# New instruction orders on three engines in the recurrence stage of a four-layer mixer kernel

## The edit

Blocks 0 to 9 of the loop now go through one function with the same order. TensorE does the first third of the next block's down product at the end of a pass, the modulated product and the turn of the third layer's output ahead of the fourth recurrence step, the logits behind the second step, and the turn of the states at the end. ScalarE does the first gate ahead of the four roundings of rows (three, the state, then the fourth), turns the rounded rows behind the second gate, does the roundings of `round_o` two blocks ahead for two of the three parts, spreads the casts of the weights, and does `keep_states` last in a pass. VectorE splits `modulate` and `demodulate` in two each, puts the update of x ahead of the fourth step, and does `pick_steps(0)` behind the second step and `give_slots(0)` behind the third. The semaphore `ot_done` becomes one for each of the three parts.

```diff
 # TensorE
+            def down2(i, c):
+                if c == 0:
+                    need(pe, x2T_done, i)
+                    pe.wait_ge(o_first_done, i + 1)
+                else:
+                    pe.wait_ge(o_rest_done, 2 * i + c)
+                pe.matmul(GV[0][:, :], l1_down[:, c, :], oq[:, c, :], start=(c == 0), stop=(c == 2)).then_inc(o_mm, 1)
...
+            def layer2(i):
+                main, middle, tail = i < NB, 1 <= i <= NB, i >= 2
                 if tail:
                     recur(i - 2, 0)
-                if tail and i >= 3:
-                    logits(i - 3)
-                    turn_states(i - 3)
...
+                if main:
+                    down2(i, 1)
+                    down2(i, 2)
+                if tail:
+                    recur(i - 2, 1)
+                if middle:
+                    turn_q2(i - 1)
+                if i >= 3:
+                    logits(i - 3)
+                if middle:
+                    product_q2(i - 1)
+                if tail:
+                    recur(i - 2, 2)
                 if i == ROUTE_BLOCK:
                     counted3(0)
+                if main:
+                    modulated(i)
+                if middle:
+                    turn_f1(i - 1)
                 if tail:
                     recur(i - 2, 3)
+                if i >= 3:
+                    turn_states(i - 3)
+                if i + 1 < NB:
+                    down2(i + 1, 0)
 # ScalarE
+            def layer2(i):
+                middle, tail = 1 <= i <= NB, i >= 2
                 if tail:
                     recur_gate(i - 2, 0)
                 if middle:
-                    round_rows(i - 1, 2)
+                    for j in range(3):
+                        round_rows(i - 1, j)
+                if tail:
+                    recur_state(i - 2, 0)
+                if middle:
                     round_rows(i - 1, 3)
                 if tail:
-                    recur_state(i - 2, 0)
-                if ahead:
-                    round_o(i + 1, 0)
-                if tail:
                     recur_gate(i - 2, 1)
-                if tail and i >= 3:
-                    keep_states(i - 3)
-                if ahead:
-                    round_o(i + 1, 1)
-                if tail:
-                    recur_state(i - 2, 1)
-                if ahead:
-                    first_o(i + 1)
-                if tail:
-                    recur_gate(i - 2, 2)
                 if middle:
                     turn_rows(i - 1)
                 if tail:
+                    recur_state(i - 2, 1)
+                if 1 <= i < NB:
+                    high_up3(i - 1)
+                if i == NB:
+                    high_up3(NB - 1)
+                    high_down3(0)
+                if tail:
+                    recur_gate(i - 2, 2)
+                if i + 2 < NB:
+                    round_o(i + 2, 0)
+                if tail:
                     recur_state(i - 2, 2)
-                if ahead:
+                if i + 1 < NB:
                     round_o(i + 1, 2)
+                if i == NB:
+                    high_down3(1)
                 if tail:
                     recur_gate(i - 2, 3)
+                if i + 2 < NB:
+                    round_o(i + 2, 1)
                 if tail:
                     recur_state(i - 2, 3)
-                high_weights3(i - 1)
+                if i + 2 < NB:
+                    first_o(i + 2)
+                if i >= 3:
+                    keep_states(i - 3)
 # VectorE
+            def layer2(i):
+                main, middle, tail, ahead = i < NB, 1 <= i <= NB, i >= 2, i + 1 < NB
                 if tail:
                     recur(i - 2, 0)
                     low_weights3(i, 0)
+                if ahead:
+                    rest_o(i + 1, 1)
+                if main:
+                    modulate(i)
                 if tail:
                     recur(i - 2, 1)
                     low_weights3(i, 1)
+                if i == ROUTE_BLOCK:
+                    pick_steps(0)
                 if main:
-                    modulate(i)
-                if i == ROUTE_BLOCK:
-                    give_slots(0)
+                    scale_inputs(i)
+                if middle:
+                    scale_rows(i - 1)
                 if tail:
                     recur(i - 2, 2)
                     low_weights3(i, 2)
+                if i == ROUTE_BLOCK:
+                    give_slots(0)
+                if main:
+                    demodulate(i)
                 if middle:
-                    scale_rows(i - 1)
-                if ahead:
-                    rest_o(i + 1, 1)
+                    finish_x3(i - 1)
                 if tail:
                     recur(i - 2, 3)
                     low_weights3(i, 3)
-                if middle:
-                    finish_x3(i - 1)
                 if main:
-                    demodulate(i, middle)
+                    row_scales(i)
                 if ahead:
                     rest_o(i + 1, 2)
```

More of the change, by code:

```diff
@@ L310, in mixer_kernel @@
         g2_done, o_done = map(sem, ["g2_done", "o_done"])
-        (ot_done, o_first_done, o_rest_done, o_mm, x2T_done, modx_done, l2_mm, norm_done, linv_done, q2_done, q2T_mm, qT_done, acc_mm, f1_done,
+        ot_done = [sem(f"ot_done{c}") for c in range(3)]
+        (o_first_done, o_rest_done, o_mm, x2T_done, modx_done, l2_mm, norm_done, linv_done, q2_done, q2T_mm, qT_done, acc_mm, f1_done,
          fT_mm, x3T_done) = map(sem, [
-             "ot_done", "o_first_done", "o_rest_done", "o_mm", "x2T_done", "modx_done", "l2_mm",
+             "o_first_done", "o_rest_done", "o_mm", "x2T_done", "modx_done", "l2_mm",
              "norm_done", "linv_done", "q2_done", "q2T_mm",
@@ L752, in counted3, with turn_q2 @@
                           stop=True).then_inc(before_mm, 1)
-            def layer2(i, main=True, middle=True, tail=True):
+            def down2(i, c):
[5 more added lines that the diff above has]
+                pe.matmul(GV[0][:, :], l1_down[:, c, :], oq[:, c, :], start=(c == 0), stop=(c == 2)).then_inc(o_mm, 1)
+            def turn_q2(i):
+                pe.wait_ge(q2_done, BS * (i + 1))
+                need(pe, qT_done, i)
+                for j in range(BS):
+                    last = pe.transpose(tile(GV[2], j), q2[:, j, :], ident)
+                last.then_inc(q2T_mm, 1)
@@ new lines, in product_q2, with modulated @@
+            def product_q2(i):
+                pe.wait_ge(qT_done, i + 1)
+                need(pe, f1_done, i)
+                for j in range(BS):
+                    last = pe.matmul(tile(GV[3], j), qT[:, j * P:(j + 1) * P], rhs_q[:], start=True, stop=True)
+                last.then_inc(acc_mm, 1)
+            def modulated(i):
+                pe.wait_ge(modx_done, i + 1)
+                need(pe, norm_done, i)
+                for j in range(BS):
+                    last = pe.matmul(tile(GV[1], j), modx[:, j, :], prm("l2w"), start=True, stop=True)
+                last.then_inc(l2_mm, 1)
@@ L757, in layer2, with turn_f1 @@
+            def turn_f1(i):
+                pe.wait_ge(f1_done, i + 1)
+                need(pe, x3T_done, i)
+                for j in range(BS):
+                    last = pe.transpose(tile(Y, j), f1[:, j, :], ident)
+                last.then_inc(fT_mm, 1)
+            def layer2(i):
+                main, middle, tail = i < NB, 1 <= i <= NB, i >= 2
                 if tail:
                     recur(i - 2, 0)
-                if tail and i >= 3:
-                    logits(i - 3)
-                    turn_states(i - 3)
@@ L773, in layer2 @@
+                if tail:
[3 more added lines that the diff above has]
+                if i >= 3:
+                    logits(i - 3)
+                if middle:
+                    product_q2(i - 1)
+                if tail:
+                    recur(i - 2, 2)
                 if i == ROUTE_BLOCK:
                     counted3(0)
+                if main:
+                    modulated(i)
                 if middle:
-                    pe.wait_ge(q2_done, BS * i)
@@ L777, in layer2 @@
[L777 to L780, removed]
-                if tail:
-                    recur(i - 2, 2)
-                if middle:
[L784 to L794, removed]
+                    turn_f1(i - 1)
                 if tail:
                     recur(i - 2, 3)
[L797 to L802, removed]
@@ L804, in _ @@
-            layer2(0, middle=False, tail=False)
-            layer2(1, tail=False)
-            for i in range(2, NB):
+                if i >= 3:
+                    turn_states(i - 3)
+                if i + 1 < NB:
+                    down2(i + 1, 0)
+            down2(0, 0)
+            for i in range(NB + 2):
                 layer2(i)
-            layer2(NB, main=False)
-            layer2(NB + 1, main=False, middle=False)
             turn_states(NB - 1)
@@ L1158, in round_o @@
```

(53 more changed lines are left out.)

## The computation

```python
# second layer ends (o has 384 columns, rounded to 16 bits)
x = x + act_qdq(gate * up) @ lpbq_dequant(w_down).T
# third layer: scaled product, then rows rounded to 8 bits times a rounded matrix
out   = einsum('bsi,io->bso', x * ys[:, None, :], weight) * d[:, None, :]
scale = max(abs(out), axis=-1) / 127
x = x + (round(out / scale) @ q_rhs) * scale * rhs_scale
# fourth layer: recurrence over the 32 steps, then experts on its states
def step(h, z_t):
    gate = sigmoid(h @ Wh.T + z_t @ Wz.T + b)
    return tanh(h * (1 - alpha) + gate * z_t)
logits = hs @ Wg.T          # top 2 of 8 experts, slots counted in order of the tokens
x = x + experts(hs)
```

## Where the time went without the edit

| what | value |
|---|---|
| profiled execution | 797.69 us, span 795.9 us |
| busy | TensorE 73%, VectorE 70%, ScalarE 59%, GpSimd 32% |
| window 500 to 520 us, of 20 us | TensorE 14.58, VectorE 13.61, ScalarE 15.09 us, granted clock 1.00 |
| window 520 to 540 us, of 20 us | TensorE 13.78, VectorE 13.59, ScalarE 15.84 us, granted clock 1.00 |
| window 540 to 560 us, of 20 us | TensorE 13.48, VectorE 16.62, ScalarE 9.61 us, granted clock 0.78 |
| window 580 to 600 us, of 20 us | TensorE 13.37, VectorE 12.20, ScalarE 4.46 us, granted clock 0.50 |
| one rounding of a quarter block, L1172 (ScalarE) | 0.44 us |
| one rounding of `round_o`, L1158 (ScalarE) | 0.80 us |
| ScalarE idle ahead of the first L1172 at 486.56 us | 4.83 us |
| VectorE: third layer's norm L1796, update of x L1787, a step's two operations | 0.68, 0.75, 0.65 us |
| one indirect DMA of L2020, start to start | 1.26 us |

### Profiler output for the unedited kernel

The page is one execution under the profiler, slowest core; times in us unless marked ns, Lnnn a source line. Parts: engine busy times, 40 slices in busy tenths (PEclk is TensorE's granted clock), DMA queues, the critical chain, the costliest instruction groups (busy, mean ns, idle before and its releaser), DMA issues.

```text
span 795.9 us, 12780 instructions
## 1 busy us (share of the span) xinstructions
PE 581.7 (73%) x3586; PEld 493.8 (62%) x3586; DVE 559.8 (70%) x1371; ACT 467.5 (59%) x1049; POOL 252.3 (32%) x260
## 2 busy tenths in 40 slices
PE   6659999999999996779600017776767879998860
PEld 5548998999899995668400013453545668777750
DVE  6788876757666655759779885768575676677762
ACT  4545665666565652669799856784433546665530
POOL 0777754000640007400000000001762740176374
PEclk9999999999999999989955559998856979999995
DMA  8938633112331112100000004000112322245341
GB/s 330 359 127 298 198 99 89 31 45 58 98 84 32 32 28 72 35 0 1 0 0 0 0 3 155 2 1 10 51 46 64 106 90 78 83 131 153 92 136 62
DMA packets 67248, 65.25 MB, mean 82 GB/s; under 512 B 8304, under 2 KB 56944, under 8 KB 67184
## 3 DMA queue, kind: packets, MB, share of 16 engines
q1 hardware_dynamic: 58992, 47.52, 19.2%
q0 software_dynamic: 8192, 16.92, 7.1%
HBM read 31.34 MB, written 33.07 MB: 81 GB/s over the span
## 4 chain that ended last, share of the span: by engine, by line
PE 45%; DVE 19%; ACT 15%; POOL 7%; issue 7%; DMA 5%; SPq 1%; POOLq 0%; DVEq 0%; ACTq 0%
PE bank L567 4%; POOL xrows L2020 4%; PE bank L555 4%; PE bank L877 3%; ACT gate_s L1096 3%; PE bank L546 3%; PE bank L548 3%; PE bank L547 3%; PE bank L590 2%; ACT gate_s L1108 2%; POOL xrows L1985 2%; DMA xg<-xrows 2%; PE bank L853 2%; PE bank L855 2%; PE bank L854 1%
## 5 line engine op out<-in xcount | busy, mean ns | idle before, releaser
L2020 POOL DMA_INDIRECT xrows<-hsrow,idx x64 | 63.0, 984 | 255.8 <-DVE idx L1349 236.9
L1999 POOL DMA_INDIRECT hrow<-yrows,idx x64 | 62.5, 977 | 160.6 <-DMA yrows<-ysb 142.0
L2033 POOL DMA_INDIRECT hsrow<-yrows,idx x64 | 60.5, 945 | 78.1 <-DMA yrows<-ysb 59.2
L1985 POOL DMA_INDIRECT xrows<-hrow,idx x64 | 66.0, 1031 | 40.8 <-DVE idx L1349 21.6
L567 PE MATMUL bank<-wall,hT_hi 128*128 (+1 forms) x255 | 78.4, 342 | 0.2 <-DVE wall L1314 0.2
L877 PE MATMUL bank<-wall,hT_hi 128*128 x170 | 62.1, 365 | 16.0 <-DVE hT_lo L1904 11.3
L1465 DVE SCALAR_TENSOR_TENSOR h<-bank,xg,silu 128x352 f32<-128x352 f32 x85 | 49.5, 582 | 21.9 <-ACT silu L994 17.5
L679 PE MATMUL bank<-con,tiny 128*1 128x128 f32 x5 | 1.7, 331 | 83.0 <-DVE tiny L1618 83.0
L1899 DVE TENSOR_TENSOR h<-bank,gelu 128x256 f32<-128x256 f32 x85 | 36.0, 423 | 33.2 <-ACT gelu L1252 30.1
L994 ACT ACTIVATE silu<-bank,xg 128x352 f32<-128x352 f32 x85 | 48.2, 567 | 16.2 <-PE bank L548 15.9
L546 PE MATMUL bank<-wall,xg_hi 128*128 x170 | 56.2, 330 | 1.8 <-DVE xg_lo L1451 1.8
(11 more groups left out here) (314 smaller groups left out, 1958.3 us busy)
## 6 DMA issues: line engine op xcount, KB each, us to landing
yrows<-ysb SPq DMA_DIRECT2D x170, 64.0 KB
xrows<-zeros SPq DMA_DIRECT2D x11, 792.0 KB, 8.9
xg<-xrows SPq DMA_DIRECT2D x19, 264.0 KB, 3.0
xg<-xrows SPq DMA_DIRECT2D x19, 256.0 KB, 3.3
wall_raw<-in_w_up SPq DMA_DIRECT2D x8, 352.0 KB, 11.3
tok<-in_x SPq DMA_DIRECT2D x4, 512.0 KB, 9.2
wall_raw<-in_w SPq DMA_DIRECT2D x2, 1024.0 KB, 6.5
out<-orow SPq DMA_DIRECT2D x8, 256.0 KB, 2.2
```

The lines of the kernel that those rows point to most:

```text
L1985: nc.gpsimd.indirect_dma_start(out=xrows[c], out_offset=bass.IndirectOffsetOnAxis(ap=idx[:, k, s:s + 1], axis=0), in_=hrow[:, s, :], in_of ...
L1999: nc.gpsimd.indirect_dma_start(out=yg[:, k, s - STEP0[c], :], out_offset=None, in_=yrows[c], in_offset=bass.IndirectOffsetOnAxis(ap=idx[:, ...
L2020: nc.gpsimd.indirect_dma_start(out=xrows3[c], out_offset=bass.IndirectOffsetOnAxis(ap=idx[:, k, s:s + 1], axis=0), in_=hsrow[:, s, :], in_ ...
L2033: nc.gpsimd.indirect_dma_start(out=yg3[q % 4][:, k, j, :], out_offset=None, in_=yrows3[c], in_offset=bass.IndirectOffsetOnAxis(ap=idx[:, k ...
```

## Forecast, written ahead of the run

No engine was taken as full: instruction order bounds the recurrence stage, and the first send's start counts for the end. Terms -8 + 2.6 + 4.3 gave about -1.1 us, so 798.5 us, range 795.0 to 802.0.

## On the chip

The kernel now needs 1.1% less time.

The kernel after takes 789.58 us (789.34 to 791.11, 3 runs) where the one before took 799.72; the ratio is 0.9887, 95% interval 0.9861 to 0.9912. A longer comparison on one chip gave 791.48 us (6 runs) against 799.05 (17 runs), ratio 0.9901, interval 0.9882 to 0.9920. So the change saves 6.4 to 9.4 us by the longer comparison. The forecast was 798.5 us, with a range of 795.0 to 802.0: the direction and the mechanism were seen, the size was much too small.

The account below looks back on a forecast made before the run.

Parts of the forecast that it names:

- the first send sets the end: Expert tiles start on rows GpSimd sent; the 32 sends, 40 us in all, start at 552.67 us, and that start counts.
- the late pick: In pass 6 the pick stands behind the second step instead of the first, about 2.6 us later in the pass.
- the late copy: In pass 6 the copy of the state rows comes last, about 4.3 us behind the slot numbers, formerly 6 us ahead.
- the length of a pass: In the block loop, new orders give 9.6 us a pass, about 1.7 less than 11.4; four passes save about 7 us.
- 1.3 us at the start: At the stage's start, where ScalarE was idle 4.83 us, about 1.3 us more would be saved.
- counter-case: If a loop pass takes 10.3 us instead of 9.6, the late copy outweighs everything: first send 1.7 us later, 801.4 us.
- the forecast's -1.1 us: Shift of the first send: -8 for pass 6 beginning sooner, +2.6 for the pick, +4.3 for the state copy.
- Which orders make the pass short: In the loop, roundings on ScalarE ahead of gate and row turn, and x's update behind the fourth step, cost the rest.

Follow-up runs that it names:

- the repeated trace: Profile of a second run of the kernel after, unchanged: 791.48 us, ratio 0.9901 against the kernel before, with the first send 70.11 us from the stage's opening.

## Looking back

### Why the prediction was wrong in size and right in mechanism

**The main cause.** The end of the kernel hangs on the first of the indirect DMAs that send the recurrence's states to the experts' tiles. It starts when pass 6 of the block loop, in which experts are picked for the first 16 steps, has given the slot numbers of the rows and a copy of the states as rows. The new orders shorten a pass from 11.4 us (mean of four) to 8.65: four passes take 34.6 us where they took 45.45. With 1.96 us at the stage's start (in the repeated trace) this brings the loop to pass 6 about 12.8 us sooner; 2.35 us are given back by the later pick and 4.0 by the later state copy, and the first send is 6.6 us sooner in the repeated trace. The kernel took 791.48 us against 799.05 on the same chip, 7.6 us less.

**That the first send sets the end** was forecast and holds. With the state copy alone put ahead of the slot numbers in pass 6, the send came 4.5 us sooner, 4.0 of it from the copy, and the kernel took 788.11 us, 3.4 less than the kernel after. The experts' first product had TensorE idle 15.78 us ahead of it, so the end of the recurrence, at 571.55 us against 594.08 before, gains nothing more.

**That the late pick and the late copy cost time** was forecast at 2.6 and 4.3 us, and they cost 2.35 and 4.0 us. The copy was moved by itself; the price of the pick is read from the trace and no run moved it.

**The failed step is the length of a pass.** The forecast estimated 9.6 us a pass, 1.6 above four undisturbed steps of 2.00 us, and named no terms for these 1.6 us; with 1.3 us at the start pass 6 was to come some 8 us sooner. (Its "about 1.7" us less than 11.4 is 1.8.) Measured is 8.65 us on average and 8.76 in the steady state, so only 0.76 us on top of the steps, and a start that gained 2.0 instead of 1.3 us. These 0.76 us are the handover from one block to the next: the product of the next block's x holds up the state's product by 0.47 us, and roundings ahead of the state on ScalarE take 0.3. Four passes, each shorter by 0.95 us than forecast, and 0.7 us of start make 4.5 us, and with the smaller costs of pick and copy (0.6 us) the forecast's -1.1 us becomes about -6.2; the rest to -6.6 is the forecast's rounding of 8.3 to 8 and 0.2 us from pick to slot numbers. The sum was sensitive to this: the error of about 1 us entered it four times, while the answer was the small difference of two large numbers. Its counter-case treated only a longer pass (10.3 us), not a shorter one. And its range ended 3.5 us below the forecast, which a pass shorter by 0.9 us uses up by itself, since that one error is taken four times.

**Which orders make the pass short** the forecast left in one sentence, and the runs took it apart. With only the rounded rows as late as before, in the kernel after, a pass takes 10.41 us at the full clock where it takes 8.76, and the kernel 800.68 us: all of the gain is gone. There the fourth step's product waits 1.13 us behind its state, for the chain from the turned rows. With only the update of x behind the fourth step a pass takes 9.51 us and the kernel 793.4 us, 1.9 more. With both late it is 10.26 us a pass and 801.68 us, so they overlap. What share each of the other moved orders has was not taken apart. The places of the rounded rows are thus the largest single part once the others are there.

**They are worth nothing by themselves.** The same places put into the kernel before made it 10.8 us slower, 809.72 us, though a gain of 5 to 8 us had been expected of them. In the pass that was read the first state came sooner behind its step's product (1.9 us instead of 3.3), but the second step's product then waited behind logits, turned states and two thirds of a down product on TensorE, 2.98 us from the state (524.74) to its product (527.72), where 0.36 us is usual. Before, that work had been hidden by ScalarE's roundings. About 1.6 us of that is the lower clock, by an estimate from the same products' times at the full one. The first pass lost at the full clock too: its four states took 7.38 us instead of 6.62. Of the 10.8 us the first send shows 6.8; where the rest comes from is open. The orders of ScalarE and TensorE are one change: a state may only come early if nothing long stands ahead of its product.

**The clock.** In the kernel before and in the repeated trace of the one after the granted clock is 1.00 from 490 to 530 us. In the three kernels in which the rounded rows were placed apart from the rest (late, late with the update of x, early alone) it fell for part of 500 to 520 us to 1.2 GHz, half of 2.4 (0.81 to 0.85 in slices of 10 us), with the places moved alone again up to 542 us. With the late rows this made up about 2.2 of the 9.1 us that they cost in the four passes: two steps took 3.57 and 4.26 us where the same step took 2.81 at the full clock. The Trainium skill ("TensorE: Matmul & The Clock Gate", part 1) describes a gate that holds the array at 1.2 GHz when it has been idle and at 2.4 when it is busy. The kernel after agrees with that in pass 6: TensorE was idle 3.97 us while VectorE picked experts, the clock was 0.71 from 530 to 540 us in the repeated trace, and eight products that took 1.08 us before it took 2.06 behind it. What decides it in those three kernels stays open. TensorE had been waiting ahead of the falls, busy 0.49 of 2 us in 498 to 500 us with the rows late and 0.37 in 504 to 506 us with their places moved alone, but 0.60 of 2 us in 514 to 516 us brought no fall in the kernel before. No run kept the clock up in these kernels, so the split between order and clock is an estimate from step lengths and not measured alone.

### What to carry to other kernels

In a loop of several engines with fixed orders, find the shortest cycle (here four recurrence steps of 2.0 us) and ask of each position whether an instruction that is not part of the cycle can stand in the time in which its engine waits anyway; do this on all engines at once, since clearing one alone can lay open the block of work on the next, as it did here. When the quantity that counts is the difference of several terms, let the range follow the term that is multiplied by the number of passes, and write out what that term is made of. And when a stage gets shorter, look at which input of the next stage is now the last: here a copy of 0.57 us at the end of a pass costs about 4 us of what was won, and moving it in one pass gives 3.4 us.

### What the runs showed of the hardware

- A chain of TensorE product, tanh, two VectorE operations and tanh on 128x128 float32 tiles repeats every 1.99 to 2.02 us inside a pass, whatever else the three engines do between its links, as long as that work fits into the waits; ScalarE was busy 9.4 and TensorE 9.7 of 10 us (500 to 530 us, repeated trace) while it did.
- Moving work without changing its amount changed the granted clock of TensorE: 1.00 from 500 to 530 us in the kernels before and after, 0.81 to 0.88 in slices of 10 us from 500 to 540 us with the rounded rows alone moved.
- The stage opened up to 4.1 us apart in the eight traces (474.57 to 478.69 us), behind a wait of ScalarE of 9.64 or 9.65 us in each; times from the opening to the first state agreed to 0.5 us in the two traces of the kernel after.
